# Mixture-of-experts stage on one core: guarded weight loads, earlier slot loads, biases as matmul products

## The edit

The routing now also computes where a slot tile's owner differs from the tile before, and the weight loads of a tile carry that flag as a condition (`cond`): where it is 0 the transfer isn't made, and the raw buffers still hold the expert's weights. The waits on the load semaphores keep their counts. The split into high and low parts is still done for every tile. Slot rows are asked for at the top of the SP's step for tile j, for tile j + 1 instead of j - 1. The biases of all experts are loaded once and split in two parts; for each tile, two products with a selector (`onehot`) put the bias into PSUM ahead of the weight products, and the ReLU reads PSUM. The bias addition on VectorE and the bias loads are gone.

Also: the slot list in DRAM is filled in the first stage, with rows of x, instead of with zeros in this one; the statistics of the layer norm are taken at the end of each batch of the first stage; the logits are formed with the gate weights stationary and 512 tokens moving, then turned back; the counting products use bf16.

```diff
--- before.py
+++ after.py
...
+        slots = nc.dram_tensor("e_slots", (NS * P, D), F32).ap()
+        s_clear = sem("slots_cleared")
...
+            for i in range(0, NS, NT):
+                n = min(NS - i, NT) * P
+                sp.dma_start(slots[i * P:i * P + n, :], a["x"].rearrange("b s d -> (b s) d")[0:n, :]).then_inc(s_clear, 16)
+            sp.wait_ge(s_clear, 16 * math.ceil(NS / NT))
...
+                    for t in range(TB):
+                        i = TB * b + t
+                        dve.wait_ge(s_xa, i + 1)
+                        dve.bn_stats(stats[:, i, 0:6], X[:, i, 0:512])
+                        dve.bn_stats(stats[:, i, 6:12], X[:, i, 512:1024]).then_inc(s_xst, 1)
+                    for t in range(TB):
+                        i = TB * b + t
+                        dve.wait_ge(s_xst, i + 1)
+                        ins = dve.bn_aggr(meanvar[:, i], stats[:, i])
...
     hs = [r.take(f"e_hs{j}", [P, D], F32) for j in range(3)]
-    be = [r.take(f"e_be{j}", [P, D], F32) for j in range(2)]
+    be = r.take("e_be", [64, D], F32)
+    beh = r.take("e_be_parts", [64, D], F32R)
+    pid = r.take("e_pid", [64, 1], F32)
+    pidi = r.take("e_pidi", [64, 1], I32)
+    onehot = r.take("e_onehot", [64, NS], F32R)
...
+    selb = r.take("sel_counted", [P, NT, E], BF16)
+    lower = r.take("lower", [P, P], BF16)
+    ones = r.take("e_ones", [P, P], BF16)
+    lgT = r.take("e_logitT", [E, B, S], F32)
...
+    HT0 = [k.Region(wring_at + 2 * RING * D * 4 * b).take(f"e_HT{b}", [P, KD, S], F32) for b in range(B)]
...
-    def logits(pe, t):
-        pe.wait_ge(s_cpa, t + 1)
-        pe.wait_ge(s_cpv, t + 1)
+            eng.wait_ge(s_lgp, B)
+    def logits(pe, b):
+        pe.wait_ge(s_cpa, TB * (b + 1))
+        pe.wait_ge(s_cpv, TB * (b + 1))
         for kc in range(KD):
-            ins = pe.matmul(bank[4][:, t * E:(t + 1) * E], HT0[t % 2][:, kc, :], wg[:, kc, :], start=kc == 0,
-                            stop=kc == KD - 1)
+            ins = pe.matmul(bank[4 + b][0:E, :], wg[:, kc, :], HT0[b][:, kc, :], start=kc == 0, stop=kc == KD - 1)
         ins.then_inc(s_lgp, 1)
+    def logits_back(pe, b):
+        pe.wait_ge(s_lgc, b + 1)
+        for t in range(TB):
+            ins = pe.transpose(bank[6][:, (b * TB + t) * E:(b * TB + t + 1) * E], lgT[:, b, t * P:(t + 1) * P],
+                               k.ident[0:E, 0:E])
+        ins.then_inc(s_lgt, 1)
     with nc.Block() as block:
         @block.sync
         def _(sp):
             sp.dma_start(wg[:], a["wg"]).then_inc(s_wg, 16)
             sp.dma_start(bg[:], a["bg"].partition_broadcast(P)).then_inc(s_wg, 16)
-            sp.wait_ge(s_zero, 1)
-            sp.dma_start(Hs.rearrange("(n p) d -> p n d", p=P), bc(y[0][:], 1, NS)).then_inc(s_clear, 16)
+            sp.wait_ge(s_bz, 1)
+            for row in (0, 32):
+                sp.dma_start(be[row:row + E, :], a["be"]).then_inc(s_be, 16)
             sp.wait_ge(s_owner, 1)
-            def weights(j, e):
+            def weights(j, e, other):
                 for u in range(NU):
                     if j:
                         sp.wait_ge(s_wlo, NU * (j - 1) + u + 1)
-                    sp.dma_start(raw[:, 2 * u:2 * u + 2, :], a["we"][e, :, 2 * u:2 * u + 2, :]).then_inc(s_raw[u], 16)
-                    if j and u == 2:
-                        middle(j - 1)
-
-            def bias(j, e):
-                if j >= 2:
-                    sp.wait_ge(s_sum, j - 1)
-                sp.dma_start(be[j % 2][:], a["be"][e].partition_broadcast(P)).then_inc(s_be[j % 2], 16)
+                    sp.dma_start(raw[:, 2 * u:2 * u + 2, :], a["we"][e, :, 2 * u:2 * u + 2, :], cond=other
+                                 ).then_inc(s_raw[u], 16)
+                    if j >= 3 and u == 2:
+                        store(j - 3)
             def slots(j):
-                if j == 0:
-                    sp.wait_ge(s_fill, 16 * 2 * NT)
                 if j >= 3:
                     sp.wait_ge(s_ht, 2 * (j - 2))
                 sp.dma_start(hs[j % 3][:], Hs[j * P:j * P + P, :]).then_inc(s_hs[j % 3], 16)
...
                 sp.wait_ge(s_rel, j + 1)
                 sp.dma_start(Ys[j * P:j * P + P, :], y[j % 3][:]).then_inc(s_ys[j % 3], 16)
-            def middle(c):
-                bias(c, experts_of[c])
-                if c >= 2:
-                    store(c - 2)
-
-            experts_of = {}
             for j in range(NS):
                 e = sp.value_load(owneri[0:1, j:j + 1], min_val=0, max_val=E - 1)
-                experts_of[j] = e
-                if 1 <= j:
-                    slots(j - 1)
-                weights(j, e)
-            slots(NS - 1)
-            bias(NS - 1, experts_of[NS - 1])
+                if j == 1:
+                    sp.wait_ge(s_fill, 16 * 2 * NT)
+                    slots(0)
+                    slots(1)
+                if 1 <= j < NS - 1:
+                    slots(j + 1)
+                weights(j, e, sp.value_load(other_owner[0:1, j:j + 1], min_val=0, max_val=1) if j else None)
             for j in range(NS - 3, NS):
                 store(j)
         @block.gpsimd
         def _(pool):
-            pool.memset(y[0][:], 0.0).then_inc(s_zero, 1)
+            pool.memset(be[:], 0.0).then_inc(s_bz, 1)
             pool.memset(before[:], 1.0).then_inc(s_c, 1)
...
-            pool.wait_ge(s_clear, 16)
             for t in range(NT):
                 for i in range(2):
                     pool.indirect_dma_start(out=Hs, out_offset=bass.IndirectOffsetOnAxis(sloti[:, i, t:t + 1], 0),
...
         def _(act):
+            def logits_copied(b):
+                act.wait_ge(s_lgp, b + 1)
+                act.activation(lgT[:, b, :], bank[4 + b][0:E, :], ACT.Copy).then_inc(s_lgc, 1)
             for t in range(NT):
                 act.wait_ge(s_tp, 2 * t + 1)
-                if t >= 2:
-                    act.wait_ge(s_lgp, t - 1)
-                act.activation(HT0[t % 2][:, 0:4, :], bank[2 * t % 4].rearrange("p (c q) -> p c q", q=P), ACT.Copy
-                               ).then_inc(s_cpa, 1)
+                act.activation(HT0[t // TB][:, 0:4, t % TB * P:(t % TB + 1) * P],
+                               bank[2 * t % 4].rearrange("p (c q) -> p c q", q=P), ACT.Copy).then_inc(s_cpa, 1)
+                if t == 5:
+                    act.wait_ge(s_be, 32)
+                    act.activation(beh[:], be[:], ACT.Copy).then_inc(s_beh, 1)
+                    logits_copied(0)
+            logits_copied(1)
             def relu(j):
-                act.wait_ge(s_sum, j + 1)
-                act.activation(y[j % 3][:], y[j % 3][:], ACT.Relu).then_inc(s_rel, 1)
+                act.wait_ge(s_used, NU * (j + 1))
+                if j >= 3:
+                    act.wait_ge(s_ys[j % 3], 16 * (j // 3))
+                o = k.psum[:, 2 * (j % 2):2 * (j % 2) + 2, :].rearrange("p b q -> p (b q)")
+                act.activation(y[j % 3][:], o, ACT.Relu).then_inc(s_rel, 1)
             def high(j):
                 for i in range(2):
...
-                if half_:
-                    if t == 0:
-                        pe.wait_ge(s_wg, 32)
-                    if t >= 1:
-                        logits(pe, t - 1)
-            logits(pe, NT - 1)
-
-            pe.wait_ge(s_c, 6)
+                if half_ and t == TB:
+                    pe.wait_ge(s_wg, 32)
+                    logits(pe, 0)
+                if half_ and t == TB + 2:
+                    logits_back(pe, 0)
+            logits(pe, 1)
+            logits_back(pe, 1)
+            pe.wait_ge(s_c, 7)
             pe.wait_ge(s_lg, 6)
-            flat = sel[:].rearrange("p t e -> p (t e)")
+            flat = selb[:].rearrange("p t e -> p (t e)")
             pe.matmul(bank[5][:, 0:NT * E], lower[:], flat, start=True, stop=False)
             for t in range(NT - 1):
                 n = NT - 1 - t
-                ins = pe.matmul(bank[5][:, (t + 1) * E:NT * E], ones[:], bc(sel[:, t, :], 1, n), start=False, stop=t == NT - 2)
+                ins = pe.matmul(bank[5][:, (t + 1) * E:NT * E], ones[:], bc(selb[:, t, :], 1, n), start=False, stop=t == NT - 2)
             for t in range(NT):
-                ins = pe.matmul(bank[6][:, 0:E], ones[:], sel[:, t, :], start=t == 0, stop=t == NT - 1)
+                ins = pe.matmul(bank[7][:, 0:E], ones[:], selb[:, t, :], start=t == 0, stop=t == NT - 1)
             ins.then_inc(s_cnt, 1)
+            pe.wait_ge(s_bel, 2)
             def turn(j):
                 pe.wait_ge(s_hs[j % 3], 16 * (j // 3 + 1))
...
             turn(0)
             for j in range(NS):
                 if j >= 2:
-                    pe.wait_ge(s_sum, j - 1)
+                    pe.wait_ge(s_rel, j - 1)
+                for i in range(2):
+                    pe.matmul(bank[2 * (j % 2) + i], onehot[:, j:j + 1].to_broadcast([64, P]), beh[:, 512 * i:512 * i + 512],
+                              start=True, stop=False)
                 for c in range(KD):
                     g = j * NU + c // 2
```

(125 more changed lines are left out.)

## What the kernel has to compute

```python
def _L0_ffn_ref(x, W_gate, b_gate, W_e, b_e):
    TOP_K = 2
    logits = x @ W_gate + b_gate
    _, top_idx = jax.lax.top_k(logits, TOP_K)
    y_all = jax.nn.relu(jnp.einsum('bsd,edh->bseh', x, W_e) + b_e)
    y = jnp.take_along_axis(y_all, top_idx[..., None], axis=2)
    return y.mean(axis=2)
...
    x = x + jnp.tanh(g_xattn[0]) * _L0_xattn_ref(_layernorm(x, axis=-1), ...)
    x = x + jnp.tanh(g_ffn[0]) * _L0_ffn_ref(_layernorm(x, axis=-1), L0_ffn_W_gate, L0_ffn_b_gate, L0_ffn_W_e, L0_ffn_b_e)
    x = x + jnp.tanh(g_xattn[1]) * _L1_xattn_ref(_layernorm(x, axis=-1), ctx_1024, ctx_1024, 0, mask_SxS2_ff0)
    x = x + jnp.tanh(g_ffn[1]) * _L1_ffn_ref(_layernorm(x, axis=-1), L1_ffn_W0, L1_ffn_bias0, L1_ffn_W1, L1_ffn_bias1)
```

## Baseline

| | before |
|---|---|
| median of 3 executions | 3050.79 us (3044.4 to 3068.19) |
| profiled execution, its time and its span | 3067.26 us, span 3065.5 us |
| share of the span: PE, DVE, ACT, POOL | 78%, 70%, 51%, 18% |
| DMA in the whole run | 204.52 MB, 67 GB/s |
| weight units We_raw | 92 loads of 1024 KB, 7.7 us to landing |
| slot rows e_hs | 23 loads of 512 KB, 7.1 us to landing |
| bias rows e_be | 23 loads of 512 KB, 6.6 us to landing |
| DMA share, rate, PE clock from 1000 to 1100 us | 0.80, 298 GB/s, 0.86 |

### One profiled run, no edit

The page is one execution under the profiler, slowest core; times in us unless marked ns, Lnnn a source line. Parts: engine busy times, 40 slices in busy tenths (PEclk is TensorE's granted clock), DMA queues, the critical chain, the costliest instruction groups (busy, mean ns, idle before and its releaser), DMA issues. The chain is left out here.

```text
span 3065.5 us, 36567 instructions
## 1 busy us (share of the span) xinstructions
PE 2386.2 (78%) x12960; PEld 1935.5 (63%) x12960; DVE 2151.0 (70%) x3508; ACT 1573.3 (51%) x3399; POOL 565.5 (18%) x367
## 2 busy tenths in 40 slices
PE   4976369764547777729999989999278898898898
PEld 4754257542536555617888878888156686686686
DVE  4464554545446656668999889997987878878876
ACT  3552244522035545517989879888343443343442
POOL 1012300023110000030000000000443334334331
PEclk8586765667568888858999989999579999999999
DMA  3000000000488878740000000000100000000002
GB/s 120 1 1 0 0 1 1 1 0 0 181 327 304 300 294 304 279 163 6 1 1 1 3 10 1 1 1 1 65 25 21 14 21 18 18 21 18 18 15 110
DMA packets 48345, 204.52 MB, mean 67 GB/s; under 512 B 6538, under 2 KB 8611, under 8 KB 36004
## 3 DMA queue, kind: packets, MB, share of 16 engines
q1 hardware_dynamic: 43556, 185.40, 16.4%
q0 software_dynamic: 4608, 16.78, 1.4%
HBM read 161.26 MB, written 40.89 MB: 66 GB/s over the span
## 5 line engine op out<-in xcount | busy, mean ns | idle before, releaser
L1683 DVE CUSTOM_DVE_ANT_0 a_probs<-psum,mask 128x1024 f32<-128x1024 f32 x256 | 310.4, 1214 | 52.9 <-PE psum L1572 52.9
L1692 DVE TENSOR_TENSOR a_PT_lo<-psum,a_PT_hi 128x512 fp32r<-128x512 f32 x512 | 328.5, 683 | 14.1 <-ACT a_PT_hi L1489 14.1
L1489 ACT ACTIVATE a_PT_hi<-psum 128x512 fp32r<-128x512 f32 x512 | 276.3, 592 | 70.2 <-PE psum L1584 69.5
L1479 ACT ACTIVATE a_probs<-a_probs,a_smin 128x1024 f32<-128x1024 f32 x256 | 294.7, 1151 | 12.9 <-DVE a_smin L1683 12.9
L1584 PE MATMUL psum<-ident,a_probs 128*128 128x128 f32 x2048 | 275.6, 277 | 11.0 <-DVE a_PT_lo L1692 10.7
L1601 PE MATMUL psum<-a_PT_hi,a_V 128*64 128x256 f32 x1024 | 277.5, 299 | 1.4 <-DVE a_PT_lo L1692 1.4
L1584 PEld LDWEIGHTS psum<-ident,a_probs 128*128 128x128 f32 x2048 | 234.0, 142 | 58.0 <-issue 24.8
L1343 DVE TENSOR_TENSOR We_lo<-We_raw,We_hi 128x2048 fp32r<-128x2048 f32 x92 | 210.7, 2292 | 81.5 <-ACT We_hi L1185 81.5
L1847 POOL TENSOR_TENSOR f_v<-f_v,f_round 128x1024 f32<-128x1024 f32 x64 | 154.2, 2410 | 468.9 <-DVE f_v L2043 468.9
L1601 PE MATMUL psum<-a_PT_lo,a_V 128*32 128x256 f32 x1024 | 235.7, 279 | 0.0
L1996 PE MATMUL psum<-f_W1T_hi,f_DT_hi 128*128 128x512 f32 x448 | 187.8, 419 | 50.6 <-DVE f_W1T_lo L2010 50.6
(11 more groups left out here) (282 smaller groups left out, 5551.8 us busy)
## 6 DMA issues: line engine op xcount, KB each, us to landing
We_raw<-in_we SPq DMA_DIRECT2D x92, 1024.0 KB, 7.7
f_raw<-in_w SPq DMA_DIRECT2D x56, 256.0 KB, 2.6
e_slots<-e_y SPq DMA_DIRECT2D x1, 11776.0 KB
e_hs<-e_slots SPq DMA_DIRECT2D x23, 512.0 KB, 7.1
e_be<-in_be SPq DMA_DIRECT2D x23, 512.0 KB, 6.6
e_results<-e_y SPq DMA_DIRECT2D x23, 512.0 KB, 7.5
X<-in_x SPq DMA_DIRECT2D x2, 2048.0 KB, 8.2
out_x<-X SPq DMA_DIRECT2D x1, 4096.0 KB, 11.7
```

Of the source, the lines that this page charges most:

```text
L1479: act.activation(Pb[:, w % NPB, :], Pb[:, w % NPB, :], ACT.Exp, scale=-1.0, bias=smin[:, n % 2, h:h + 1], accum_out=rsum[:, n % 2, h:h + 1 ...
L1489: act.activation(PTh[j][:, 4 * half:4 * half + 4, h % 2, :], bank[4 + half].rearrange("p (c q) -> p c q", q=P), ACT.Copy).then_inc(done, 1)
L1683: dve.tensor_tensor_reduce(Pb[:, w % NPB, :], sc, mask[:, n % TB], -1.0, 3e38, ALU.add, ALU.min, smin[:, n % 2, h:h + 1]).then_inc(s_m, 1)
L1692: dve.tensor_tensor(PTl[j][:, c, h % 2, :], bank[4 + half].rearrange("p (c q) -> p c q", q=P), PTh[j][:, c, h % 2, :].bitcast(F32), ALU.su ...
```

## Expected

TensorE's wait for late slot rows was taken to bound the loop, then TensorE's own pace. Sum: 3051 - 154 (loop) + 15 (expert changes) - 5 (ahead of loop) = 2907 us; range 2875 to 2950 in 8 cases of 10.

## Timing with the edit

Faster: a run takes 5.1% less time than it did.

The changed kernel takes 2897.56 us (median; 2887.71 to 2911.06) beside 3055.11 us of the kernel before: ratio 0.9485, 95% interval 0.9422 to 0.9549. The forecast time was 2907 us, 9 us above the measured one.

A forecast was written before the change was run, and what follows sets the result against it.

The forecast's parts named there:

- TensorE waits for slot rows in each step: Loop over 23 slot tiles: TensorE stands 5.4 to 6 us of a 19.28 us step, 154.8 us over the loop.
- the early request and the lighter traffic: Loop: rows asked for two tiles ahead, 8 weight loads of 4 MB left of 23, so rows should arrive in time.
- queues 0.80 busy at 298 GB/s: Loop before: rows are late because SP asks one tile ahead only, behind the weights, on queues this busy.
- TensorE then sets the pace: Loop after: TensorE keeps the full clock and takes 12.4 us a step instead of 19.1, saving about 154 us.
- the bias pair: Loop step on TensorE: two bias products were to add 0.45 us.
- the eight turns: Loop step on TensorE: eight transposes, 1.97 us at the lower clock, were to take about 1 us.
- seven changes of expert: Loop: 15 us taken off the gain because 4 MB must land within a shorter step at each change.
- The 5 us expected ahead of the loop: Routing ahead of the loop: net gain of about 5 us from counting, statistics and logits together.
- The counting: Ahead of the loop: counting in bf16 should shorten a 7.15 us wait to about 2 us.
- The moved statistics: Ahead of the loop: moving the statistics should save a few us.
- the logits: Ahead of the loop: the logits in another shape may cost as much as the moved statistics save, a few us.
- The rival: Loop: unmade guarded loads hold SP 6 us per unit, step 24 us, kernel 3164 us; slower by over 1% 0.03.

## Looking back

### Why the kernel is faster, and where the prediction was right and wrong

The main cause is that the slot rows are asked for two steps of the loop earlier. Before, the sync engine asked for a tile's rows only after it had put that tile's own weights on the queues, although the rows are turned one tile ahead of their products, and TensorE stood for 4.1 to 7.0 us (5.2 on average) in each step of 19.1 us until they landed. Moving that request alone, in the kernel before, with all its loads and its bias addition kept, shortened the expert stage, from the known slots to the first gather, from 482.1 to 386.4 us, 95.7 of the 145.3 us that the whole change takes off this stretch, and brought the whole kernel from 3062.5 to 2970.6 us. Replacing the bias loads by products takes it on to 356.9 us (this run had the routing's new form too, which lies ahead of the stretch), and leaving out repeated weight loads to 336.8 us. The order matters: counted with late rows, leaving out the loads is worth 53.4 us instead of 20.1 us. The early request is worth 95.7 us in the kernel before, 85.7 us with all loads and the biases as products, and 52.5 us with the loads left out too, each time more than the other part measured beside it (39.4, 53.4 and 20.1 us).

- That TensorE waits for slot rows in each step and that this bounds the loop was right. Its wait for rows fell from 154.8 to 39.9 us, 114.9 us beside the 143.9 us by which the loop became shorter, and what is left is the arrival of the first tile. That TensorE loses its full clock at each wait was right too, and is a second part of the gain: in the step read for the forecast the granted clock was 0.50 (the lower level) in the 4 us after the wait, with products 0.42 us apart instead of 0.23, so that turns and products together took 13.8 us, against 11.8 us in the changed kernel without its bias products.
- That the early request and the lighter traffic would together bring the rows in time was right as a whole, but the reading that queues 0.80 busy at 298 GB/s leave too little room was wrong. With every weight load still made and the rows early, the queues moved 377 GB/s at a share of 0.99 and the step was 13.5 us. The 298 GB/s weren't a limit but a mean: weights could only be asked for when the raw buffers came free, and these waited for TensorE, which waited for the rows. One step of the kernel before shows it (stretch, length, busy us of PE, PEld, DVE, ACT and POOL, granted PE clock, DMA share, GB/s):

```profile
965.00:969.00 4.00, 3.96 (x14) 3.47 (x15) 1.38 (x2) 2.55 (x3) 0.00 (x0) 0.50 0.98 414
969.00:978.00 9.00, 9.00 (x41) 7.43 (x40) 6.88 (x3) 5.95 (x4) 0.00 (x0) 1.00 0.57 167
978.00:984.30 6.30, 0.96 (x5) 0.45 (x3) 3.42 (x2) 1.31 (x2) 0.00 (x0) 0.87 1.03 416
```

  While TensorE worked at the full clock the queues moved 167 GB/s, and afterwards 416 GB/s, while TensorE stood waiting for the rows. The Trainium skill, page "HBM Reference", section "Specifications (TRN2)", says that one core streaming alone gets well above its share of about 358 GB/s; the 377 and 379 GB/s of the runs with early rows and all loads lie above that share too.
- That TensorE then sets the pace at the full clock was right: it is busy in 100 of 100 us at a granted clock of 1.00, where it was 0.86 before, and without the bias products the stretch became 20.3 us shorter. The step was forecast at 12.4 us and is 12.67 us. The term that was too small is the bias pair, 0.88 us instead of 0.45 us; the eight turns were a little too dear, 0.8 us instead of about 1.
- The 15 us set aside for seven changes of expert were not needed: all 21 steps from the second to the last tile's turn are 12.67 to 12.68 us long, with and without a change. 23 steps of 12.67 us are 291.4 us, and the 3.0 us by which the loop is longer lie in its first and last tile. The forecast loop gain was 154 - 15 = 139 us, the measured one 143.9 us.
- The 5 us expected ahead of the loop were 19.8 us, counted from the last write of the first stage to the loop's first turn. (The two profiles alone give 16.0 us, because the first stage ended 3.8 us later in the one of the changed kernel.) The counting fell further than forecast, from 7.15 to 0.71 us instead of about 2. The moved statistics saved 4.0 us (from that write to the first normalised tile 19.2 us in both profiles without the change and 15.2 us in all six with it), as forecast. The term that failed is the logits, set down as a possible loss: they gained 9.6 us. Before, each of the last tiles took about 5 us of TensorE, which was busy 22.00 of the 22.00 us from 800 to 822 us at a granted clock of 0.50; afterwards two blocks of products with 512 tokens moving took 7.03 us each, and the clock was 0.84 from 780 to 820 us. No run separates the new shape from the clock.
- The rival, a load that isn't made but still holds the sync engine, did not come up. The request is still issued 92 times, 60 of them with nothing to move; the tile view of the changed kernel gives its duration on the sync engine as least, median and greatest ns:

```profile
L1125 SPq DMA_DIRECT2D We_raw<-in_we x92: 73/84/767, 821.8 to 1129.2; - x92
```

84 ns is below the 331 ns that the shortest request for slot rows takes, and from 880 to 1140 us, inside the loop, no engine waits for a load.

So the forecast time, 2907 us against 2897.56 us, was close because the wait that it removed was the right one, and in part by luck. The changes of expert were 15 us too dear, of which the loop's two ends took 3 us, and the part ahead of the loop was 15 us too small a gain; the step was 0.27 us too short (6 us over 23 steps); and the first stage's end, which moves by 35 us between the profiles, lies in every measured time. The traffic was given a larger part than the runs leave it.

What stays open is whether the biases would be cheaper on VectorE now that nothing else holds the loop: the products cost 20.3 us of TensorE's time, and the transfers that they spare were worth 34.4 us only with late rows and all loads. That was not run. Nor were the parts ahead of the loop taken apart; their gains are read from the two profiles.

### What to carry to other kernels

When an engine waits for a small transfer, look first at where its request stands in the issuing engine's order and what that engine waits for ahead of it. A busy queue below its best rate can be the effect of the stall and not its cause: here one moved request raised the rate from 304 to 379 GB/s in the stretch from 900 to 1000 us, and the bytes stayed the same. The Trainium skill, page "DMA: Bandwidth & Descriptors", section "Rules for kernel authors", says to issue a DMA early and wait late; here the transfer even became slower, from 7.1 to 9.5 us to landing, and its wait still went away.

Two changes that remove the same wait don't add up: undone singly, the left-out loads and the early request cost 20.1 and 52.5 us of the stretch, and undone together 105.9 us. So each should be undone alone and both together before a gain is put down to one of them. And where an engine has become the pace, work moved onto it counts in full: the two bias products of each of 23 tiles cost 20.3 us.

### What the hardware showed that was not expected

- Rows asked for late wait almost only behind weights: with the repeated loads left out but the rows late, 31.8 of the 34.8 us of waits in the loop lie in the seven steps in which an expert's weights were loaded (up to 7.3 us each), and the median row transfer lands in 3.3 us.
- A transfer of 512 KB takes 3.3 us to landing on lightly used queues, 7.1 us in the kernel before and 9.4 to 9.5 us where the queues are 0.97 to 1.00 busy.
- Two products of 64 rows against 512 columns cost 0.88 us a step between products that follow each other every 0.23 us. In the trace the pair starts 0.32 us after the product ahead of it, the next weight product 0.65 us after the pair's start, and the one behind that 0.34 us later; why was not tried.
- TensorE can be busy without a break at the lower clock: 22.00 of 22.00 us at 0.50 in the logits of the kernel before, with products of 8 columns and turns.
